# Twelve key products ahead of the loop, exponentials in one run and scores signalled in pairs, in a four-layer cross attention network

### What is the reference?

```python
def _L3_xattn_ref(x, cond, wq, bq, wkv, bkv, wp, bp):
    q = _qdq(x) @ _qdq(wq).T + bq                 # _qdq: int8 fake-quant along the last axis
    kv = cond @ wkv.T + bkv                       # cond: 6272 x 256
    k, v = jnp.split(kv, 2, axis=-1)
    ...
    attn = jax.nn.softmax(jnp.einsum('bnhd,bmhd->bhnm', q, k) * scale, axis=-1)
    o = jnp.einsum('bhnm,bmhd->bnhd', attn, v).reshape(B, N, C)
    return _qdq(o) @ _qdq(wp).T + bp
```

### Which lines change?

- The first twelve key products are computed before their units and written, with the bias, over the columns of `ctx_t` they came from: units 0 to 7 during the self attention of layer 2, and units 8 to 11 around the start of the cross attention of layer 3. Two of the value tiles start later, and a few `keep_streaming` matmuls are replaced.
- In the loop ScalarE does the four exponentials of a unit without its copy of transposed probabilities between them, and the key copy behind them.
- The scores of a unit are two pairs with a signal and a wait each; the first transposes of the unit before stand ahead of or between them.
- The sums of absolute weights in the loop go from VectorE (3 whole ones) to ScalarE (6 halves). The ternary steps of the last feed-forward start at unit 15 in place of 10, and three of the twelve are left to the last attention and feed-forward.
- The merge of the first groups goes through bank 6.
- In layer 1 the ternary steps are spread otherwise over the cross attention, the attention and the feed-forward. A few `fill` matmuls are added in layer 0.

```diff
+        def fill(bank, n, cols=256):
 
             for _ in range(n):
-                M.matmul(ps[:, 5, 0:cols], ones[:, :], cst[:, 0:cols], start=True, stop=True)
+                M.matmul(ps[:, bank, 0:cols], ones[:, :], cst[:, 0:cols], start=True, stop=True)
+
+        def keep_streaming(n):
+            fill(5, n)
 
         def project_cols(bank, at, w, outs):
...
+            fill(5, 4)
             swap_tensor("whole_max", 1, num("mxv", 2), 2, 0)
+            fill(5, 3)
             whole_pv_tensor("l0x")
 
...
+            fill(2, 2)
             M.wait_ge(S("layers"), 1)
             bias_tensor(1, rows[:, 0:D], 2)
+            fill(2, 2)
             turn_tensor("l0a_h")
             M.wait_ge(*cols_of("l0a_h"))
             project_cols(3, 0, wa0[:, 0], D)
...
 
+        def feed_forward_quarter(i, q):
+            part = slice(q * FW // 4, (q + 1) * FW // 4)
+            ins = tern_part("l1f", i, ffn1[i][:, part], tern_of(ffn1[i])[:, part], part1[:, 0:FW // 4])
+            if q < 3:
+                vlink(ins)
+            else:
+                ins.then_inc(S("ffn_tern"), 1)
+                V.wait_ge(S("ffn_tern"), i + 1)
...
             V.tensor_copy(qcat_of[:, 4:8], ps[:, 4, :].rearrange("p (h c t) -> p h c t", h=4, c=2)).then_inc(S("l1x_qcat"), 1)
-            V.wait_ge(*product("l1f_sums"))
-            for m in range(3):
-                vlink(V.tensor_scalar(num(f"l1f_sc{m}"), ps[:, 7, m:m + 1], 1.0 / (FF * D), 1e-5, ALU.mult, ALU.add))
...
-            feed_forward_weights(0, 1)
+            V.wait_ge(*product("l1f_sums"))
+            for m in range(3):
+                vlink(V.tensor_scalar(num(f"l1f_sc{m}"), ps[:, 7, m:m + 1], 1.0 / (FF * D), 1e-5, ALU.mult, ALU.add))
+            feed_forward_weights(0, 0)
             V.wait_ge(*l1x_product("olat"))
             V.tensor_copy(olat_sb[:, :, :].rearrange("p j t -> p (j t)"), ps[:, 5, :]).then_inc(S("l1x_copies"), 1)
-            feed_forward_weights(1, 0)
-            feed_forward_weights(1, 1)
+            feed_forward_weights(0, 1)
             V.wait_ge(*out_of("l1x"))
             V.tensor_tensor(x[:, :], ps[0:T, 7, 0:D], x[:, :], ALU.add).then_inc(S("layers"), 1)
 
...
-            l3_values_scalar(4, 5)
+            l3_values_scalar(4, 6)
             A.wait_ge(S("softmax_shifted"), 2)
             A.activation(p1[:, :, :], p1[:, :, :], ACT.Exp).then_inc(S("softmax_exp"), 1)
-            l3_values_scalar(5, 9)
+            l3_values_scalar(6, 9)
             A.wait_ge(*l1x_product("pturned1"))
             A.activation(p1_t[:, 4:8, :].rearrange("p b r -> p (b r)"), ps[0:KB, 4, :], ACT.Copy).then_inc(S("l1x_p_t_act"), 1)
             l3_values_scalar(9, 11)
...
...
             V.wait_ge(S("layers"), 4)
             norm_vector("l1a")
             turn_vector("l1a_h")
-            feed_forward_weights(2, 0)
+            feed_forward_weights(1, 0)
             V.wait_ge(S("attn_qk"), ATTNS.index("l1a") + 1)
             vlink(V.tensor_scalar(fm_e[:, 0:128], ps[:, 0, 0:128], 0.0, None, ALU.min))
...
                                    ALU.add).then_inc(S("l1a_fm"), 1)
+            feed_forward_quarter(1, 2)
             V.wait_ge(*l1a_product("l1a_kv"))
             kvp = ps[:, 3, 0:KC * (P + 1)].rearrange("p (k n) -> p k n", k=KC)
             for k in range(KC):
                 vlink(V.tensor_tensor(kv_sb[:, k, 0:P], kvp[:, k, 0:P], c_("blockdiag"), ALU.mult))
                 vlink(V.tensor_scalar(kv_sb[:, k, P:P + HT], c_("headmask"), kvp[:, k, P:P + 1], None, ALU.mult))
             V.memset(num("dummy"), 0.0).then_inc(S("l1a_kv_sb"), 1)
+            feed_forward_quarter(1, 3)
             V.wait_ge(*l1a_product("l1a_num"))
             res = ps[0:T, 4, 0:KC * (P + HT)].rearrange("p (k n) -> p k n", k=KC)
...
             M.wait_ge(S("ffn_hid_t"), FFNS.index(L) + 1)
-            M.wait_ge(S("ffn_tern"), 3 * FFNS.index(L) + 3)
             for k in range(FF // P):
+                if k == FF // P // 2:
+                    M.wait_ge(S("ffn_tern"), 3 * FFNS.index(L) + 3)
                 ins = M.matmul(ps[0:T, 6, P:P + D], ff_t[:, k, :], dn[:, k, :], start=k == 0, stop=k == FF // P - 1)
             ins.then_inc(S("ffn_out"), 1)
...
-            feed_forward_weights(2, 1)
+            feed_forward_weights(2, 0)
             ffn_hidden_vector("l1f")
             fake_quant(ff_h, ff_h, True, 1e-5, "ffn_hid", whole=True)
+            feed_forward_weights(2, 1)
             ffn_end_vector("l1f")
 
...
         NV_CUT = (46, 48, 49, 49, 49, 49)
+        EARLY = 12
+        KEY_BANKS = (5, 7, 0, 1, 5, 7, 1, 2, 1, 3, 6, 7)
+
+        def early_keys_tensor(u0, u1):
+
+            for u in range(u0, u1):
+                m, n0, w = u % 2, 4 * P * (u // 2), 4 * P
+                if u >= 4:
+                    M.wait_ge(S("l3_key"), 2 * (u // 2) - 2)
+                for k in range(KC):
+                    ins = M.matmul(ps[:, KEY_BANKS[u], 0:w], wkv3[:, 0, k, m * P:(m + 1) * P], ctx_t[:, k, n0:n0 + w],
+                                   start=k == 0, stop=k == KC - 1)
+                ins.then_inc(S("l3_key_ps"), 1)
+
+        def early_keys_scalar(g):
+
+            A.wait_ge(S("l3_key_ps"), 2 * g + 2)
+            for m in range(KC):
+                n0, w = 4 * P * g, 4 * P
+                A.activation(ctx_t[:, m, n0:n0 + w], ps[:, KEY_BANKS[2 * g + m], 0:w], ACT.Identity,
+                             bias=cols[:, 6 + m:7 + m]).then_inc(S("l3_key"), 1)
 
         def value_tile(n):
...
         def l2a_scalar():
+            early_keys_scalar(0)
             l3_values_scalar(NV_CUT[0], NV_CUT[1])
             heads_turn_rows_scalar("l2a")
             l3_values_scalar(NV_CUT[1], NV_CUT[2])
             pack_scalar(2)
-            heads_scalar("l2a")
+            heads_scalar("l2a", lambda: early_keys_scalar(1), lambda: (early_keys_scalar(2), early_keys_scalar(3)))
 
         def l2a_tensor():
-            l3_values_tensor(NV_CUT[0], NV_CUT[1])
+            early_keys_tensor(0, 2)
             turn_tensor("l2a_h")
             M.wait_ge(S("l2a_tern"), 4)
             M.wait_ge(*cols_of("l2a_h"))
             widened = lambda w: w.unsqueeze(2).to_broadcast([P, KVH, H // KVH, DH])
             project_sides(0, lambda k: wq2[:, k, :], lambda k: widened(wk2[:, k])).then_inc(S("attn_qk"), 1)
             project_sides(1, lambda k: widened(wv2[:, k]), lambda k: widened(wv2[:, k])).then_inc(S("attn_vp"), 1)
+            M.wait_ge(S("l3_key"), 2)
+            l3_values_tensor(NV_CUT[0], NV_CUT[1])
             heads_turn_rows_tensor("l2a")
+            early_keys_tensor(2, 3)
             l3_values_tensor(NV_CUT[1], NV_CUT[2])
             M.wait_ge(S("l3_val"), NV_CUT[2])
-            heads_tensor("l2a", lambda: keep_streaming(5), lambda: None)
-            keep_streaming(1)
+            M.wait_ge(S("heads_v"), 2 * (HEADS.index("l2a") + 1))
+            heads_tensor("l2a", lambda: early_keys_tensor(3, 5), lambda: early_keys_tensor(5, 6))
+            fill(3, 2)
             swap_tensor("l2a_amax", 1, amax_, 1, 0, 0)
+            early_keys_tensor(6, 7)
             turn_sides_tensor("l2a_o")
             M.wait_ge(*cols_of("l2a_o"))
             project_rows(0, wo2, 0, D).then_inc(S("projected"), 1)
+            early_keys_tensor(7, 8)
+            fill(3, 3)
 
 
...
-            M.wait_ge(S("l3_val"), NT)
+            M.wait_ge(S("l3_key"), 8)
...
 
-        FFN3_SUMS, FFN3_SCALES, FFN3_TERN = 4, 9, 10
+        FFN3_SUMS, FFN3_SCALES, FFN3_TERN = 4, EARLY + 3, EARLY + 3
+        TERN_IN_L3X = 9
+        junk3 = r3[:, 4 * KC * D:4 * KC * D + FW // 4].bitcast(BF16)
+
+        def out_bank3(g):
+
+            return 6 if 2 * g + 5 < EARLY else 4
+
+        def keys_of(u, r):
+
+            if u < EARLY:
+                return ctx_t[r, u % 2, tile3[u // 2] * P:tile3[u // 2] * P + width3(u)]
+            return keys3[u % 2][r, 0:width3(u)]
 
         def width3(u):
             return GROUP_TILES[u // 2] * P
...
 
...
                     V.wait_ge(S("l3x_ot"), g + 1)
-                    V.tensor_tensor(acc3, acc3, ps[:, 4, 0:D], ALU.add).then_inc(S("l3x_merged"), 1)
+                    V.tensor_tensor(acc3, acc3, ps[:, out_bank3(g), 0:D], ALU.add).then_inc(S("l3x_merged"), 1)
                 else:
                     V.wait_ge(S("l3x_e"), 2 * QUAD)
                     vlink(V.tensor_copy(den3, sums3[:, 0, :]))
...
                     V.wait_ge(S("l3x_wquant"), u + 1)
-                if FFN3_SUMS <= u < FFN3_SUMS + 3:
-                    ffn3_sums(u - FFN3_SUMS)
-                if FFN3_TERN <= u < FFN3_TERN + 12:
+                if FFN3_TERN <= u < FFN3_TERN + TERN_IN_L3X:
                     ffn3_tern(u - FFN3_TERN)
             merge(GROUPS - 1)
             vlink(V.reciprocal(den3, den3))
...
                 if u >= 2:
-                    A.wait_ge(S("l3x_s"), u - 1)
+                    A.wait_ge(S("l3x_s"), 2 * u - 2)
                 A.activation(keys3[u % 2][:, 0:width3(u)], ps[:, 6, 0:width3(u)], ACT.Identity,
```

(124 more changed lines are left out.)

### What did one profiled run look like?

The page is one execution under the profiler, slowest core; times in us unless marked ns, Lnnn a source line. Parts: engine busy times, 40 slices in busy tenths (PEclk is TensorE's granted clock), DMA queues, the critical chain, the costliest instruction groups (busy, mean ns, idle before and its releaser), DMA issues.

```text
span 545.1 us, 8334 instructions
## 1 busy us (share of the span) xinstructions
PE 440.1 (81%) x3101; PEld 258.4 (47%) x3101; DVE 356.0 (65%) x844; ACT 207.5 (38%) x497; POOL 22.7 (4%) x33
## 2 busy tenths in 40 slices
PE   2788989999878889698666868888888888877772
PEld 0255644454555664565342334555555555545441
DVE  4623448444467564785877748797788888775534
ACT  0030235322721342342220146666666666562010
POOL 0002720000000000000000000000000000000000
PEclk9979689999979998999765979999999999999975
DMA  8999997967200119209300080000000000000000
GB/s 264 373 349 411 319 317 281 350 221 303 77 1 0 39 36 348 90 2 366 135 1 1 5 328 0 1 2 2 1 1 2 1 2 2 1 1 2 1 0 5
DMA packets 27729, 63.26 MB, mean 116 GB/s; under 512 B 3975, under 2 KB 17192, under 8 KB 25514
## 3 DMA queue, kind: packets, MB, share of 16 engines
q1 hardware_dynamic: 27050, 61.99, 32.3%
q0 software_dynamic: 640, 0.74, 0.5%
HBM read 62.66 MB, written 0.07 MB: 115 GB/s over the span
## 4 chain that ended last, share of the span: by engine, by line
PE 45%; DVE 27%; issue 18%; ACT 7%; POOL 1%; DMA 1%; DVEq 0%; POOLq 0%; SPq 0%; ACTq 0%
PE ps L1902 5%; ACT scr L1838 5%; PE ps L812 4%; DVE scr L1759 4%; PE ps L1913 3%; PE ps L1535 3%; PE ps L1892 3%; PE ps L459 2%; PE ps L491 2%; PE ps L1925 2%; PE ps L830 2%; PE ps L834 2%; PE ps L1635 2%; PE ps L288 1%; ACT w L1829 1%
## 5 line engine op out<-in xcount | busy, mean ns | idle before, releaser
L1838 ACT ACTIVATE scr<-ps,scr 128x512 f32<-128x512 f32 (+1 forms) x104 | 68.3, 669 | 55.6 <-DVE scr L1760 45.8
L1759 DVE TENSOR_REDUCE scr<-ps 128x2 f32<-128x1024 f32 (+1 forms) x48 | 55.4, 1153 | 17.1 <-PE ps L1902 16.9
L1913 PE MATMUL ps<-cst,scr 128*128 128x128 f32 x392 | 53.9, 279 | 4.8 <-DVE w L1770 3.8
L1913 PEld LDWEIGHTS ps<-cst,scr 128*128 128x128 f32 x392 | 42.0, 141 | 29.6 <-issue 24.7
L1535 PE MATMUL ps<-kept,ctx_tm 128*128 128x256 f32 x196 | 50.4, 406 | 5.8 <-ACT ctx_v L1541 3.7
L1892 PE MATMUL ps<-ctx_tm,kept 128*128 128x512 f32 (+1 forms) x104 | 47.0, 575 | 0.0
L1535 PEld LDWEIGHTS ps<-kept,ctx_tm 128*128 128x128 f32 x196 | 37.7, 201 | 16.6 <-ACT ctx_v L1541 4.3
L1902 PE MATMUL ps<-w,scr 32*128 32x512 f32 (+1 forms) x208 | 29.3, 632 | 10.8 <-ACT scr L1838 9.5
L1541 ACT ACTIVATE ctx_v<-ps 128x256 f32<-128x256 f32 x49 | 18.6, 382 | 36.2 <-PE ps L1535 35.9
L459 PE MATMUL ps<-ctx_tm,ht 128*64 128x512 f32 (+1 forms) x104 | 26.7, 659 | 4.2 <-DMA ctx_tm<-in_ctx_t 3.7
L256 POOL TENSOR_TENSOR sm<-sm,half_m 64x1 f32<-64x1 f32 x13 | 7.1, 544 | 505.2 <-DVE sm L244 494.4
(11 more groups left out here) (402 smaller groups left out, 756.8 us busy)
## 6 DMA issues: line engine op xcount, KB each, us to landing
r<-in_experts_in SPq DMA_DIRECT2D x16, 768.0 KB, 4.8
ctx_tm<-in_ctx_t SPq DMA_DIRECT2D x12, 512.0 KB, 9.2
ctx_v<-in_ctx SPq DMA_DIRECT2D x12, 512.0 KB, 9.7
r<-in_experts_out SPq DMA_DIRECT2D x16, 384.0 KB, 3.3
r<-in_ctx SPq DMA_DIRECT2D x12, 512.0 KB, 8.7
ctx_v<-in_l1x_w SPq DMA_DIRECT2D x1, 2560.0 KB, 13.9
ctx_v<-in_l1x_w SPq DMA_DIRECT2D x1, 1280.0 KB, 12.8
w<-in_l_w SPq DMA_DIRECT2D x1, 1088.0 KB
```

What stands on the lines that cost most here:

```text
L1759: vlink(V.tensor_reduce(gmax3[:, 2 * i:2 * i + 2], scores, X, ALU.max, negate=True))
L1838: A.activation(prob3[u % 2][:, j, 0:width3(u)], ps[:, j, 0:width3(u)], ACT.Exp, bias=nrun3[:, g, h:h + 1], accum_out=sums3[:, g, h:h + 1]) ...
L1913: ins = M.transpose(ps[:, 4 + j % 2, i * P:(i + 1) * P], prob3[u % 2][:, j, i * P:(i + 1) * P], ident)
```

### How fast was the old version?

| what | us |
|---|---|
| time, median of 3 runs (lowest, highest) | 544.34 (543.52, 547.68) |
| the profiled execution: its own time, its span | 546.91, 545.1 |
| busy in the span: TensorE, VectorE, ScalarE, GpSimd | 440.1, 356.0, 207.5, 22.7 |
| chain that ended last, by engine: TensorE, VectorE, issue, ScalarE | 45%, 27%, 18%, 7% |
| loop: exponential (L1838, 104 times), mean of one | 0.669 |
| loop: maximum over two banks (L1759, 48 times), mean of one | 1.153 |
| loop: copy of transposed probabilities on VectorE (L1770), mean of one | 0.66 |
| loop: ternary step of a quarter weight (L1742, L1743), mean of each | 0.482, 0.751 |
| loop: sum of absolute weights (L1721, 3 times), mean of one | 2.283 |

### Did it help?

Run time went down by 3.2%.

The changed kernel takes 527.51 us (median of three runs, 526.77 to 529.14), against 544.34 us before (543.52 to 547.68): a ratio of 0.9681, 95% interval 0.9609 to 0.9754, 16.8 us less. The profiled executions are 546.91 us before and 526.77 us after, with spans of 545.1 and 525.0 us.

A forecast was written before the change was run, and what follows sets the result against it. It took the layer 3 loop as bound by a chain through all three engines, 6.9 us a unit, and later units as held by TensorE. Terms: -14 + 2 - 7 - 4 + 2 - 1.5 + 1 = -21.5, so 522.8 us; range 514 to 533.

The forecast's parts named there:

- 14 us less: Layer 3 cross attention, units 0 to 11: without key product and key copy, 69 us for 83, at 5.4 us a unit.
- 2 of which the sums on ScalarE would give back: Layer 3 loop: the absolute sums, now on ScalarE at the end of six units, cost about 2 us.
- 4 us for two weight quantizations: Layer 3 loop, units 0 to 11: two weight quantizations stay and add 4 us to the 5.4 us a unit.
- TensorE's time: Units 0 to 11: without 2 x 1.72 us of key products, TensorE has 8.8 us a pair of units.
- a signal for each pair lets the first maximum start half a score group earlier: Layer 3 loop, units 0 to 11: claimed as shortening the unit, within the estimate of 5.4 us; no size of its own.
- 7 us less: Layer 3 loop, units 12 to 25: held by TensorE at about 6.1 us in wide units, 0.6 us a unit gained.
- the run of exponentials, which it mentioned only as a risk: Layer 3 loop: the new order of copies and exponentials gives back the rest of the gain, in the 545 us case.
- 4 us less, from ternary work moved off the path into idle time: Layer 1: two ternary stretches leave the path, some 2.5 us each; quarters placed in the linear attention give 1 back.
- 2 us lost to the early keys: Layer 2: eight key products go into TensorE's idle time; some delay the head products, costing about 2 us.
- 1.5 us won by a steadier clock in the up products: Layer 2: the steadier clock returns about 1.5 of the 9.04 us of the up products.
- the forecast's way to a slower kernel: Low-clock early keys block layer 2's small products over 3 us each, loop stays latency bound: 545 us; within 1% 0.05, slower 0.02.
- three ternary quarters in the last layers: Last layers, behind the loop: three ternary quarters placed there cost about 1 us.

### Why the time fell, and where the prediction was right and wrong

The time fell by 16.8 us, 544.34 to 527.51, mainly because the loop over the context in layer 3 became shorter, 175.4 to 158.3 us in the profiles. It runs in 26 units of four score products each, two pairs. Two changes carry its gain. First, twelve of the 26 key products (1.72 us each on TensorE, with a copy on ScalarE) are done ahead of the loop: with them put back into the loop it took 166.4 us, 8.1 more. Second, ScalarE does the four exponentials of a unit in a run, where before the last two stood behind two copies (from the first to the end of the fourth it was 3.76 us in a late unit before, and is 2.69 now): with the early keys out and the exponentials split again the loop took 177.6 us, 11.2 more still, and the kernel 545.11 us, a ratio of 0.996 to the kernel before (546.45 us beside it). The two overlap: with the exponentials alone split again the loop took 163.7 us, 5.4 more. What is left of the change in the loop when both are out (a signal for each score pair, scores ahead of the second transposes, the sums on ScalarE, later ternary steps) makes it 2.2 us longer than before; none of these was taken out alone in that state, nor was the run of exponentials put into the kernel before by itself, so the 11.2 us hold for the new order of the rest. Next to the loop stands layer 1, 4.1 us shorter.

Point by point:

- The forecast was 522.8 us with a range of 514 to 533. The direction and the range held; the gain was 16.8 us at the medians (20.1 in the profiled executions) for 21.5 forecast.
- For units 0 to 11 it forecast 14 us less, 2 of which the sums on ScalarE would give back. Measured: 83.2 to 69.9 us, 13.3 less. That the size came out is partly luck. The forecast had 5.4 us a unit and 4 us for two weight quantizations; the trace has 5.84 us a unit and no stretch in which the quantizations show (the two units that hold them take 5.71 and 5.73 us). The sums gave nothing back: units with one (scores at 360.0 and 366.0 us) are followed by the next after 5.93 and 5.75 us, and one without (371.7) after 5.93. And about 1 us is clock (the first four scores took 2.1 us before and 1.1 after), and about 1 us more a step that moved to a later unit, told of below.
- The step that failed there is TensorE's time. The forecast gave it 8.8 us for two units, the 12.21 before less two key products; it was busy for 10.95. The 2.1 us between are the score pairs, set apart by transposes: two score products alone hold TensorE for 1.06 us, as long as four side by side do (1.07), and the forecast put that at nothing. With the pairs side by side the first twelve units took 65.4 us, 4.5 less. The reason it gave for a gain, that a signal for each pair lets the first maximum start half a score group earlier, did not bear it out either: the maximum stands behind VectorE's copy of a transposed block and starts 1.3 us after the first pair is done.
- The Trainium skill (TensorE: Matmul & The Clock Gate, section "Why this matters for your kernels") states that products over 32 rows which land in distinct row groups run concurrently, and that one of them alone takes as long as one over 128 rows. This case's trace agrees with the first part: 1.06 us for two, 1.07 us for four; one alone is in no run here.
- For units 12 to 25 it forecast 7 us less, from a TensorE time of 6.1 us a unit, the sum of its products. This step failed by size: 3.8 us less, 92.2 to 88.4. A wide unit takes 6.5 us (13.07 us for two), of which TensorE is busy for 6.2. It waits 0.34 us in each, before the fourth transposes, for ScalarE's copy that frees their bank: the scores, which stood between the transposes before and hid that copy, now stand ahead of them. Another 1.3 us or more is a shift: the step that makes the scales of the ternary weights was in unit 9 before and is in unit 14 now, and has only changed rows.
- Nor did the forecast price the run of exponentials, which it mentioned only as a risk. With the exponentials split again in the changed kernel, units 0 to 11 took 70.1 us (69.9 with the run) and the others 93.6 us (88.4), more than the 92.2 of the kernel before. Without the run the late units would have gained nothing.
- In layer 1 it forecast 4 us less, from ternary work moved off the path into idle time. Measured: 65.7 to 61.5 us, 4.1 less; with the steps of layer 1 put back, 65.6 us.
- In layer 2 it forecast 2 us lost to the early keys and 1.5 us won by a steadier clock in the up products. Measured: 2.2 us less over the layer, in one trace each. The loss does not show: from the head products to the up products it is 21.4 us before and 21.9 after, but 20.2 in a run with the same code there at a granted clock of 1.00 for 0.92. The low clock did strike one of the early key products, as the forecast's way to a slower kernel had it for all: it took 3.64 us. The up products went from 9.04 to 7.10 us, the granted clock of the stretch that begins with them from 0.85 to 1.00. With no early keys but the added unread matmuls ahead of them the up products took 7.09 us too, so the early keys are not needed for that gain; the unread matmuls alone were not taken out.
- For three ternary quarters in the last layers it forecast 1 us lost; the stretch behind the loop grew by 0.6, 50.4 to 50.9. In the other runs with this code it took 49.9 to 52.6 us, so the term can be neither confirmed nor denied.
- What it left out: layer 1 begins 2.7 us later in the profile of after than in that of before (143.0 against 140.3 us). In the six other profiles with changed code it begins at 141.7 to 144.1 us, and at 143.0 with the added matmuls of layer 0 removed, so they are not the reason. Whether 140.3 us was one lucky execution of the kernel before, of which there is one trace, stays open; so does anything else in the change that could reach so far forward.

### What carries over to other kernels?

An engine that takes its work in order should do first what has its inputs: a copy that waits for another engine belongs behind the work of the present unit, and a place in the middle cost 0.4 us a unit here. A group of small products that run side by side is one unit of TensorE time, so putting other work between its halves doubles its price (4.5 us in twelve units); a signal for each half works as well with the halves side by side. Before stretches of two kernels are compared, look whether a step moved from one to another. Where an engine becomes the limit, its floor is its products and the waits for banks between them; read the waits from a unit of the trace rather than sum the products.

### What did the runs show of the hardware?

Four products of 32 rows by 512 columns take 1.07 us side by side, and two take 1.06. In one execution, with layers 0 and 1 as before the change, 11 us of the loop ran with TensorE at 1.2 GHz (granted clock 0.50), and three units took 20.1 us, where the same code at 2.4 GHz took 15.2: in the scatter of a single profile such an episode weighs more than most of the effects looked for here. In the 7 us ahead of the fall TensorE was busy for 6.1 us at a granted clock of 0.93; in the changed kernel the same units kept 1.00. What made the clock fall was not found. A shorter case stands at the loop's start: its first four scores took 2.1 us in the kernel before and in both kernels without early keys, and 1.14 us in the changed one.
